# A transformer layer on eight cores: head chunks split one step later, the row sum reordered in two steps, and the softmax rows of the single-batch steps joined by a ratio

## The diff under test

Four things change. The head chunks from 4 on are split one step later, one at a time around step 1; in step 1 ScalarE splits its chunk after the first exponentials. In steps 1 and 6 (`ROWS_FIRST`) VectorE weighs the rows of a batch entry before it splits the low half of the next q and k pair. The low half of the values is taken right after the first maximum in steps 2, 7, 9 and 11 (before: 2 and 9), and in step 7 TensorE does the projection of step 8 between the scores of the two batch entries. In the 16 single-batch steps the two row tiles are joined as probs0 + (r1/r0) probs1, without scaling the first tile; the factor r0 comes in when ScalarE rounds the sum to its high half and when the low half is formed, and this low half is now made by VectorE at the start of the next step, not by GpSimd.

```diff
+ROWS_FIRST = (1, FULL - 2)
+VALUES_LO_EARLY = (2, FULL - 1, FULL + 1, FULL + 3)
...
-for step, chunks in {0: "h2", 1: "h3 h4", 2: "h5 h6", 3: "h7 f0", 4: "h8 h9", 5: "h10 f1", 6: "h11 h12", 7: "h13", 8: "h14", 9: "h15",
+for step, chunks in {0: "h2", 1: "h3", 2: "h4 h5", 3: "h6 f0", 4: "h7 h8", 5: "h9 f1", 6: "h10 h11", 7: "h12", 8: "h13", 9: "h14", 10: "h15",
                      11: "f2", 13: "f3", 16: "l0"}.items():
...
+                elif i == FULL - 1:          # TensorE
+                    scores(i, [0])
+                    project(FULL)
+                    scores(i, [1])
...
-                nc.scalar.copy(wsum_hi[:, columns(i)], flat[:, columns(i)]).then_inc(wsum_hi_ready, 1)
+                if i < FULL:
+                    nc.scalar.copy(wsum_hi[:, columns(i)], flat[:, columns(i)]).then_inc(wsum_hi_ready, 1)
+                else:
+                    act.wait_ge(rinv_ready, BATCHES_BEFORE[i + 1])
+                    nc.scalar.activation(wsum_hi[:, columns(i)], flat[:, columns(i)], ACT.Identity, scale=first_rinv(i)).then_inc(wsum_hi_ready, 1)
...
+                if i == FULL + 3:            # ScalarE
+                    split_values_hi(i - 2)
                 for n in SPLIT_EARLY[i]:
                     split_pair_hi(n, batches(n)[0])
-                if 0 < i < FULL:
+                if 1 < i < FULL:
                     for piece in todo[:1]:
                         split_hi(piece)
-                if i >= 2:
+                if i >= 2 and i != FULL + 3:
                     split_values_hi(i - 2)
...
                 exponentials(i, first)
+                if i == 1:
+                    split_hi(todo[0])
...
+            def weigh_second_row(i, j, n, rows):
+
+                dve.wait_ge(wsum_lo_ready, i)
+                first, second = j * QT, j * QT + 1
+                nc.vector.reciprocal(rinv[:, rows], rowsum[:, rows]).then_inc(rinv_ready, 1)
+                dve.wait_ge(rinv_ready, n + 1)
+                nc.vector.tensor_tensor(row_ratio[:, j:j + 1], rinv[:, second:second + 1], rowsum[:, first:first + 1], ALU.mult).then_inc(ratio_ready, 1)
+                dve.wait_ge(ratio_ready, i - FULL + 1)
+                nc.vector.scalar_tensor_tensor(wsum[:, j, :], probs[:, j, 1, :], row_ratio[:, j:j + 1], probs[:, j, 0, :],
+                                               ALU.mult, ALU.add).then_inc(wsum_ready, 1)
+
+            def split_wsum_lo(i):
+
+                dve.wait_ge(wsum_hi_ready, i + 1)
+                flat = wsum[:].rearrange("p j s -> p (j s)")
+                nc.vector.scalar_tensor_tensor(wsum_lo[:, columns(i)], flat[:, columns(i)], first_rinv(i), wsum_hi[:, columns(i)].bitcast(F32),
+                                               ALU.mult, ALU.subtract).then_inc(wsum_lo_ready, 1)
...
                 if i >= 2:                   # VectorE
                     weigh_values(i - 2)
+                if i > FULL:
+                    split_wsum_lo(i - 1)
...
-                if i in (2, FULL + 1):
+                if i in VALUES_LO_EARLY:
                     split_values_lo(i - 2)
...
+                first, *others = batches(i)
+                if i in ROWS_FIRST:
+                    weigh_rows(i, first)
                 for n in SPLIT_LATE[i]:
                     split_pair_lo(n, batches(n)[0])
...
-                if i >= FULL:                # GpSimd
-                    split_wsum_lo(i)
```

More of the change, by code:

```diff
@@ L242, in layer_kernel @@
         probs = work.sb("probs", [P, NB, QT, S])
-        half, wsum = work.sb("half_sum", [P, NB, S]), work.sb("wsum", [P, NB, S])
+        wsum = work.sb("wsum", [P, NB, S])
         wsum_hi, wsum_lo = work.sb("wsum_hi", [P, TOK], F32R), work.sb("wsum_lo", [P, TOK], F32R)
@@ L304, in layer_kernel @@
         negmax, rowsum, rinv = little(NB * QT), little(NB * QT), little(NB * QT)
+        row_ratio = little(NB)
         stats2, meanvar2 = little(QT, 6), little(QT, 2)
@@ L364, in layer_kernel @@
         rinv_ready, half_ready, wsum_ready = sem("rinv_ready"), sem("half_ready"), sem("wsum_ready")
+        ratio_ready = sem("ratio_ready")
         wsum_hi_ready, wsum_lo_ready = sem("wsum_hi_ready"), sem("wsum_lo_ready")
@@ L420, in first_probs, with first_rinv @@
             return ps_s[j][:, 0:S] if i < FULL else probs[:, j, 0, :]
+        def first_rinv(i):
+            _, b, _ = STEPS[i]
+            return rinv[:, b * QT:b * QT + 1]
         def pair_columns(i, j):
@@ L1244, in weigh_rows @@
                 dve.wait_ge(probs_ready, QT * (n + 1))
+                if i >= FULL:
+                    weigh_second_row(i, j, n, rows)
+                    return
                 nc.vector.reciprocal(rinv[:, rows], rowsum[:, rows]).then_inc(rinv_ready, 1)
                 dve.wait_ge(rinv_ready, n + 1)
-                share = first_probs(i, j) if i < FULL else half[:, j, :]
-                nc.vector.tensor_scalar(share, first_probs(i, j), rinv[:, j * QT:j * QT + 1], None, ALU.mult).then_inc(half_ready, 1)
+                share = first_probs(i, j)
+                nc.vector.tensor_scalar(share, share, rinv[:, j * QT:j * QT + 1], None, ALU.mult).then_inc(half_ready, 1)
                 at_least(dve, wsum_lo_ready, i)
@@ L1468, in _ @@
                     split_pair_lo(n, batches(n)[0])
-                if 2 <= i < POOL_VALUES + 2 and i not in (2, FULL + 1):
+                if 2 <= i < POOL_VALUES + 2 and i not in VALUES_LO_EARLY:
                     split_values_lo(i - 2)
@@ L1478, in _ @@
                     routing(0, range(*((5, 6) if since == 7 else (6, 8))))
+                first, *others = batches(i)
+                if i in ROWS_FIRST:
+                    weigh_rows(i, first)
                 for n in SPLIT_LATE[i]:
                     split_pair_lo(n, batches(n)[0])
-                first, *others = batches(i)
-                if others:
+                if others and i not in ROWS_FIRST:
                     weigh_rows(i, first)
@@ L1485, in _ @@
                     routing(0, range(8, 12))
+                if i in ROWS_FIRST:
+                    weigh_rows(i, 1)
                 for n in SPLIT_LATE[i]:
@@ L1488, in _ @@
                         split_pair_lo(n, 1)
-                for j in others or [first]:
-                    weigh_rows(i, j)
+                if i not in ROWS_FIRST:
+                    weigh_rows(i, others[0] if others else first)
                 if since == 4:
@@ L1497, in _ @@
             weigh_values(NSTEPS - 2)
+            split_wsum_lo(NSTEPS - 1)
             mask_a(0, 0)
```

## The computation

```python
# per core: B=2 batch entries, S=256 tokens, D=256 channels, 16 heads of 128
h = layernorm(x) * (1 + ca) + sa
q, k, v = split(h @ w_qkv)
scores = einsum('bhqd,bhkd->bhqk', q, k) / sqrt(128)
probs = softmax(scores, axis=-1)
values = einsum('bhqk,bhkd->bhkd', probs, v)   # = v times the COLUMN SUMS of probs
x = x + ga * (values @ w_o)
...                                            # then norm, a router over 8 experts, top 2,
x = x + gb * ffn_with_low_rank_experts(h2)     # a gated FFN with low-rank experts
```

## Baseline

| | before |
|---|---|
| median of 3 runs | 242.38 us (242.23 to 242.73) |
| the profiled execution | 242.61 us, span of its slowest core 240.8 us |
| TensorE busy | 233.7 us (97%) |
| VectorE busy | 177.5 us (74%) |
| ScalarE, GpSimd busy | 145.1 us, 144.6 us (60% each) |
| granted TensorE clock | 1.00 on the slowest core |

### Its profile

How to read it: one execution, slowest core, us unless ns; L and a number is a source line. 1 busy time by engine, 2 the same in 40 slices (tenths; PEclk the granted TensorE clock), 3 DMA queues, 4 the chain that set the end, 5 groups by cost and what they waited for, 6 DMA issues and landing times.

```text
span 240.8 us, 5357 instructions; the slowest of 8 cores (239.5 to 240.8 us)
## 1 busy us (share of the span) xinstructions
PE 233.7 (97%) x1935; PEld 228.3 (95%) x1935; DVE 177.5 (74%) x387; ACT 145.1 (60%) x390; POOL 144.6 (60%) x159
## 2 busy tenths in 40 slices
PE   7999999999989999999999999999999999999994
PEld 7899999999979999999999989999999999999993
DVE  1756789898878678998988985899777675333393
ACT  2187888889986675747568776843555243333340
POOL 2255598888886564665554637798958854333320
PEclk9999999999999999999999999999999999999999
DMA  5998434755155000202020000042200001000001
GB/s 115 260 317 286 159 95 137 203 159 174 44 159 174 3 1 3 67 20 91 6 84 0 1 3 0 16 163 90 87 3 0 0 3 45 3 1 3 1 0 44
DMA packets 5930, 18.17 MB, mean 75 GB/s; under 512 B 912, under 2 KB 1552, under 8 KB 5776
## 3 DMA queue, kind: packets, MB, share of 16 engines
q1 hardware_dynamic: 5616, 17.77, 24.7%
q10 hardware_dynamic: 288, 0.07, 0.1%
HBM read 17.31 MB, written 0.52 MB: 74 GB/s over the span
## 4 chain that ended last, share of the span: by engine, by line
PE 67%; DVE 16%; ACT 6%; issue 4%; DMA 4%; SPq 1%; DVEq 0%; ACTq 0%
PE ps_s L147 5%; PE ps_s L149 5%; PE ps_s L148 5%; PE ps_o L147 4%; PE ps_o L148 4%; PE ps_o L149 4%; DMA raw_chunk<-heads 4%; DVE pair L1230 4%; PE ps_k L147 4%; PE ps_k L148 3%; PE ps_k L149 3%; PE ps_q L148 3%; PE ps_q L147 3%; PE ps_q L149 3%; DVE wsum L1252 3%
## 5 line engine op out<-in xcount | busy, mean ns | idle before, releaser
L1592 POOL TENSOR_TENSOR wsum_lo<-wsum,wsum_hi 128x256 fp32r<-128x256 f32 (+1 forms) x24 | 22.2, 924 | 29.9 <-ACT wsum_hi L996 29.9
L1237 DVE TENSOR_REDUCE small<-ps_s 128x2 f32<-128x512 f32 x32 | 21.9, 685 | 8.4 <-PE ps_s L149 8.2
L1583 POOL TENSOR_TENSOR qk_lo<-raw_chunk,qk_hi 128x512 fp32r<-128x512 f32 x16 | 20.6, 1288 | 9.2 <-ACT qk_hi L956 9.2
L996 ACT CAST wsum_hi<-wsum 128x256 fp32r<-128x256 f32 (+1 forms) x24 | 11.5, 479 | 24.2 <-DVE wsum L1252 24.2
L1628 POOL TENSOR_TENSOR first_weighted<-glu,weightT 128x256 f32<-128x256 f32 x14 | 10.7, 765 | 22.7 <-DVE glu L1367 22.7
L979 ACT ACTIVATE probs<-ps_s,small 128x256 f32<-128x256 f32 x48 | 22.6, 475 | 2.8 <-DVE small L1237 2.5
L1583 POOL TENSOR_TENSOR vo_lo<-raw_chunk,vo_hi 128x512 fp32r<-128x512 f32 x16 | 20.6, 1291 | 4.3 <-ACT vo_hi L956 4.3
L1583 POOL TENSOR_TENSOR late_lo<-raw_chunk,late_hi 128x512 fp32r<-128x512 f32 x14 | 19.4, 1398 | 1.1 <-DVE chosen_by_rank L1332 1.0
L147 PE MATMUL ps_s<-pair 128*128 128x256 f32 x64 | 18.3, 286 | 1.0 <-DVE wsum L1252 1.0
L147 PE MATMUL ps_o<-values_lo,vo_hi 128*128 128x256 f32 x64 | 17.8, 279 | 0.0
L148 PE MATMUL ps_s<-pair 128*128 128x256 f32 x64 | 17.8, 278 | 0.0
(11 more groups left out here) (345 smaller groups left out, 1019.0 us busy)
## 6 DMA issues: line engine op xcount, KB each, us to landing
raw_chunk<-heads SPq DMA_DIRECT2D x15, 512.0 KB, 5.1
raw_chunk<-ffn SPq DMA_DIRECT2D x12, 512.0 KB, 4.1
mod_rest_sb<-mod_rest SPq DMA_DIRECT2D x1, 1024.0 KB, 8.6
x_sb<-x_tok SPq DMA_DIRECT2D x2, 256.0 KB, 4.5
mod_first_sb<-mod_first SPq DMA_DIRECT2D x1, 512.0 KB, 7.0
raw_chunk<-heads SPq DMA_DIRECT2D x2, 256.0 KB, 6.9
x2T<-x_chan SPq DMA_DIRECT2D x1, 512.0 KB, 7.3
yT<-y_out SPq DMA_DIRECT2D x3, 128.0 KB, 2.4
```

The lines of the kernel that those rows point to most:

```text
L996: nc.scalar.copy(wsum_hi[:, columns(i)], flat[:, columns(i)]).then_inc(wsum_hi_ready, 1)
L1237: nc.vector.tensor_reduce(negmax[:, j * QT:(j + 1) * QT], score_bank(i, j)[:].rearrange("p (q s) -> p q s", q=QT), AX.X, ALU.max, negate=T ...
L1583: nc.gpsimd.tensor_tensor(lo, source, hi.bitcast(F32), ALU.subtract).then_inc(w_lo_ready, 1)
L1592: nc.gpsimd.tensor_tensor(wsum_lo[:, columns(i)], flat[:, columns(i)], wsum_hi[:, columns(i)].bitcast(F32), ALU.subtract).then_inc(wsum_lo ...
```

## Forecast, written ahead of the run

The prediction took TensorE to bound the kernel where the change acts. It summed 0.6 + 0.1 + 0.3 = 1.0 us off 242.38, so 241.4 us, a ratio of 0.996, with a range of 240.8 to 242.3 us.

## On the chip

New time over old: 1.0145, so slower.

| | before | after |
|---|---|---|
| median of 5 runs | 242.38 us | 246.19 us (245.39 to 246.54) |
| ratio | | 1.0145, 95% interval 1.0128 to 1.0162 |
| span of the slowest core | 240.8 us | 243.6 us |
| VectorE, GpSimd busy | 177.5, 144.6 us | 180.9, 133.5 us |

The kernel became 1.45% slower; this figure is formed from all the runs, and the two medians alone would give 1.57%. The profiled execution is one of the shorter ones, 245.45 us with a granted clock of 1.00. In the three executions from 246.19 to 246.54 us the cores with the longest spans (244.4 to 244.7 us) show a mean granted clock of 0.991 to 0.993. These three are 0.7 to 1.1 us longer than the profiled one, and part of that may come with the lower clock; no trace shows where in them.

What follows compares the result with a forecast made beforehand.

Steps and rivals of the forecast that it cites:

- The two waits up to step 8: TensorE's idle 0.35 us around steps 1 and 2 and 0.61 us before step 7: expected back 0.3 and 0.6 + 0.1 us.
- TensorE hides either; I count 0: 16 single-batch steps: VectorE work about 0.3 us less per step, or some 0.3 us more, hidden by TensorE, worth 0.
- The rival in the prediction: Last five single-batch steps: VectorE-ScalarE loop about 0.4 us longer than TensorE's step each; end near 243.3 us; chance of slower 0.08.

## Looking back

### Why the prediction was wrong

The forecast was 241.4 us, a gain of 1.0 us; measured were 246.19 us, 1.45% slower.

**The main cause.** In the 16 single-batch steps VectorE's weighted sum and low half, each 0.48 us when undisturbed, took up to 1.60 and 1.52 us because GpSimd's splitting of weights ran at the same moment. It did so because the change had taken from GpSimd the low half, and with it the wait that had kept its splits behind VectorE's sum. Between 76 and 146 us the two groups took 10.2 us each, against 7.8 and 7.7 us with GpSimd held back. TensorE, full before, then idled 2.38 us from 93 to 101 us and 1.25 us from 109 to 117 us, mostly for the column sums that need this low half. With GpSimd made to wait for VectorE's low half before it splits weights, and nothing else changed, the ratio went from 1.0145 to 0.9965 (0.9941 to 0.999); with the old row sum put back it was 0.997 (0.9954 to 0.9987).

**The two waits up to step 8: right in kind.** The prediction counted 0.6 us for the scores of step 7 and 0.1 us more there, and 0.3 us around step 1. From 15 to 77 us TensorE's idle time fell from 1.10 us to 0.01 us, and with the old row sum put back and the rest of the change kept, the kernel is 0.3% faster than before, about 0.7 us (0.3 to 1.1 us by the interval), where 1.0 us was expected. Which of the parts (rows first, later chunks, the projection between the scores, early low halves) gives how much was not separated.

**The step that failed: "TensorE hides either; I count 0".** The prediction put the new row sum at nothing, because TensorE was full in those steps. It cost 1.75% of the time, about 4.2 us: the ratio is 1.0145 with it and 0.997 with the old form in its place. The working behind the 0 took the durations of single operations as fixed (a scaling of 0.98 us less, 0.17 + 0.48 us more). It noted that the scaling was slowed, but not by what. Two scalings of the kernel before, of the same shape:

```profile
91.39 0.35 DVE L1248 TENSOR_SCALAR half_sum<-probs,small 128x256 f32<-128x256 f32 x1
...
102.55 0.98 DVE L1248 TENSOR_SCALAR half_sum<-probs,small 128x256 f32<-128x256 f32 x1
```

The excess goes with the GpSimd subtraction beside it (102.08 to 103.37 us, while the scaling ran from 102.55 to 103.53 us). With the scaling gone, other VectorE operations with two SBUF inputs met GpSimd's work: the weighted sum and its low half in the changed kernel, and even with GpSimd held back the low half of the values, 1.18 us in place of 0.42 us. And GpSimd's own removed work, 0.74 us a step waiting for VectorE's sum, was its clockwork: without it, its four FFN pieces ran back to back and met two VectorE operations in one step.

The Trainium skill says under "SBUF — State Buffer", section "Who interferes with whom", that a VectorE instruction with two SBUF inputs contends with a GpSimd instruction that reads SBUF. The trace agrees on who collides: the weighted sum and the low half, with all their tensors in SBUF, took 1.60 and 1.52 us in place of 0.48 us, while operations with a PSUM input stayed at 0.42 and 0.68 us. The same section of the Trainium skill says that the order of issue decides who blocks. The spans here do not bear that out plainly: the sum's began at 95.28 us, 0.03 us ahead of GpSimd's at 95.31 us, and it was the sum that was stretched.

**The rival in the prediction: right chain, wrong length.** It named the loop of maximum, exponentials, weighted sum, high half and low half, gave it 0.4 us too much in the last five steps, and 243.3 us with a chance of 0.08 for slower. The loop is where the loss is, but not by its own length: undisturbed it takes 3.65 us a step, below TensorE's 3.77 us. What the rival named, a loop too long in the last five steps, did show once GpSimd was held back, but only as one wait of TensorE of 0.26 us. The loss sits in the steps with FFN weights on GpSimd, where one turn took 5.47 us (91.98 to 97.45 us). Given the 0.96 to 0.98 us scalings in view, the chance of slower was far too small.

### What to carry to other kernels

Before moving an elementwise operation from GpSimd to VectorE, look at which of VectorE's neighbours read only SBUF and what GpSimd does at that moment: a row that is twice as long as its twin elsewhere points to a collision, which can pass to another such operation when the row is removed. Work taken off an engine also removes the wait that came with it; an engine that is busy 55% of the time may have been kept out of the way by that wait alone. Here one wait for the low half, put on GpSimd in the steps with weights to split, turns a loss of 1.45% into a gain of 0.35%.

### What the runs showed of the hardware beyond that

- A tiny operation is stretched as well: the ratio of two 128x1 columns took 0.52 us at 94.73 us beside a GpSimd rounding that ended at 95.23 us, against 0.16 us undisturbed. The reciprocal with its one input took 0.17 us at 94.53 us, while GpSimd was busy.
- GpSimd is delayed as well: its rounding took 0.81 us at 92.50 us, while VectorE's low half (91.98 to 92.84 us) was still running, against 0.61 us.
- An idle time of TensorE of 2.20 us was followed by some 3.5 us of matmuls at half rate, in the kernel with the low half after the maximum; idle times of 1.58 and 0.84 us in the traced execution of the changed kernel were not, and its stretches from 93 to 101 and 109 to 117 us show a granted clock of 1.00. Shorter idle times can end the same way: with the old chunk schedule, one core idled 1.44, 1.17 and 0.42 us within some 8 us and then ran at half rate for some 3.5 us (a granted clock of 0.79 from 93 to 101 us), while another core of the same execution idled 1.43, 1.07 and 0.41 us and kept 1.00.
